# Denominators inverted per group of 250 nodes, and a shared bias folded into the experts' bias rows

**Trace summary.** One profiled execution on the slowest core, in us unless ns is written; L12 is line 12 of the kernel. 1 busy time (PEld: TensorE's weight loads), 2 busy tenths in 40 slices (PEclk: granted clock), 3 DMA queues, 4 the chain that ended last, 5 costly groups with the idle time before them and its releaser, 6 DMA issues. The chain is left out here.

```text
span 4182.0 us, 62967 instructions
## 1 busy us (share of the span) xinstructions
PE 3057.2 (73%) x15264; PEld 2475.2 (59%) x15264; DVE 3108.0 (74%) x5803; ACT 1441.0 (34%) x5685; POOL 2029.9 (49%) x2065
## 2 busy tenths in 40 slices
PE   1454367777777777777777777777748999999998
PEld 1443356556665656666666666666636777777776
DVE  9999888888888888888888888888883544444444
ACT  2232233333333333333333433433322222222222
POOL 1000177777777777777777777777720000000000
PEclk9766678888888878888888878888878888888888
DMA  3211266666666666666666666666630000000000
GB/s 106 80 66 40 73 174 175 174 175 175 174 174 174 174 174 175 175 175 175 175 175 174 175 175 174 174 175 175 174 98 13 23 15 22 16 20 20 17 20 10
DMA packets 356503, 504.62 MB, mean 121 GB/s; under 512 B 149002, under 2 KB 224300, under 8 KB 356447
## 3 DMA queue, kind: packets, MB, share of 16 engines
q0 software_dynamic: 156800, 409.93, 34.8%
q1 hardware_dynamic: 199647, 94.03, 8.2%
HBM read 574.37 MB, written 33.39 MB: 145 GB/s over the span
## 5 line engine op out<-in xcount | busy, mean ns | idle before, releaser
L638 POOL DMA_INDIRECT att_kv<-kv_rows,att_idx x1960 | 1958.2, 999 | 598.5 <-issue 582.3
L759 PE MATMUL att_sums_ps<-att_onehot,att_ev 128*128 128x128 f32 x7840 | 1290.5, 332 | 0.0
L759 PEld LDWEIGHTS att_sums_ps<-att_onehot,att_ev 128*128 128x128 f32 x7840 | 1185.6, 239 | 76.1 <-issue 72.5
L702 DVE TENSOR_TENSOR att_prod<-att_kv,att_row_ps 128x2048 f32<-128x2048 f32 x245 | 560.6, 2288 | 392.8 <-DMA att_kv<-kv_rows,att_idx 392.6
L712 DVE TENSOR_REDUCE att_raw<-att_prod 128x64 f32<-128x2048 f32 x245 | 558.6, 2280 | 0.0
L1086 POOL TENSOR_TENSOR mlp_rstd<-mlp_var,mlp_minus_half 125x2 f32<-125x2 f32 x75 | 51.9, 692 | 1002.6 <-DVE mlp_var L1126 1002.6
L665 DVE TENSOR_TENSOR att_ev<-att_kv,att_e_ps 128x512 f32<-128x512 f32 x490 | 527.1, 1076 | 8.9 <-issue 6.3
L828 ACT ACTIVATE att_ev<-att_kv,att_e_act 128x32 f32<-128x32 f32 x1960 | 442.3, 308 | 62.4 <-PE att_sums_ps L762 52.3
L800 PE MATMUL att_maxT_ps<-ident,att_rowmax 128*8 128x128 f32 x245 | 68.9, 281 | 416.5 <-DVE att_rowmax L726 416.2
L821 ACT ACTIVATE att_e_ps<-att_shifted 128x64 f32<-128x64 f32 x245 | 55.8, 228 | 889.0 <-DVE att_shifted L656 889.0
L1155 DVE TENSOR_TENSOR mlp_z<-mlp_yb_ps,mlp_pre 125x512 f32<-125x512 f32 x25 | 17.3, 692 | 383.7 <-PE mlp_yb_ps L1302 383.7
(11 more groups left out here) (190 smaller groups left out, 4547.2 us busy)
## 6 DMA issues: line engine op xcount, KB each, us to landing
att_kv<-kv_rows,att_idx POOLq DMA_INDIRECT x1960
att_q<-q_rows SPq DMA_DIRECT2D x245, 128.0 KB, 3.2
kv_rows<-order_qkv SPq DMA_DIRECT2D x48, 256.0 KB, 2.0
mlp_h<-h_rows SPq DMA_DIRECT2D x25, 250.0 KB
mlp_xr<-in_x_dram SPq DMA_DIRECT2D x25, 250.0 KB
out_dram<-mlp_res SPq DMA_DIRECT2D x25, 250.0 KB
order_h<-in_x_dram SPq DMA_DIRECT2D x6, 1024.0 KB
q_rows<-order_qkv SPq DMA_DIRECT2D x48, 128.0 KB, 1.7
```

Of the source, the lines that this page charges most:

```text
L638: pool.indirect_dma_start(out=kv[b][:, j, :], out_offset=None, in_=K.kv_dram, in_offset=bass.IndirectOffsetOnAxis(ap=idx[:, u, j:j + 1], a ...
L702: nc.vector.tensor_tensor(prod[:], kv[b][:, :, 0:D], q_ps.unsqueeze(1).to_broadcast([P, SL, D]), ALU.mult).then_inc(multiplied, 1)
L759: nc.tensor.matmul(att_ps[u % 2][:, k, :], ev[u % 2][:, j, k * P:(k + 1) * P], onehot[:, b, :], start=j == 0, stop=j == SL - 1)
```

**Starting point.**

| | before |
|---|---|
| time, median of 3 | 4183.89 us (4182.64 to 4185.94) |
| profiled execution: time | 4183.8 us |
| profiled execution: span | 4182.0 us |
| granted TensorE clock, mean over the span | 0.81 |
| busy over the span: TensorE / VectorE / ScalarE / GpSimd | 73% / 74% / 34% / 49% |
| 3200 to 4000 us: TensorE busy in each 200 us | 184 us |
| 3200 to 4000 us: VectorE busy in each 200 us | 91 to 93 us |
| 3200 to 4000 us: granted clock | 0.85 to 0.87 |

**Computes.**

```python
e = jnp.exp(scores - m[src])
denom = jax.ops.segment_sum(e, src, num_segments=nV)
w = e / denom[src]
att = jax.ops.segment_sum(w[:, :, None] * v[dst], src, num_segments=nV).reshape(nV, N * H)
pre = _layer_norm(att @ W_o + node_embeddings, ln1_g, ln1_b)
...
shared = relu(relu(x @ sW1 + sb1) @ sW2 + sb2) @ sW3 + sb3
all_out = ... einsum('ebag,ego->ebao', h, eW3) + eb3[:, None, None, :]
gates = jax.nn.softmax(x @ gW + gb, axis=-1)
topv, topi = jax.lax.top_k(gates, 2)
topw = jax.nn.softmax(topv, axis=-1)        # the two weights sum to one
gated = jnp.sum(sel * topw[:, :, None, :], axis=-1)
return shared + gated
```

**Patch.** The clamp and the reciprocal of the denominators move from `denT` (8 partitions x 6378 columns, once) to the spread denominators of each group (128 partitions x 500 columns, 25 times). The shared layer's last bias is added once on VectorE to the four experts' bias rows, and the one-row bias matmuls and their row of ones are gone.

```diff
+        rec = sb("rec", [P, 2, N], F32)
...
-            load(s_b3[:], A.s_b3.rearrange("(o n) -> o n", o=1))
+            load(s_b3[E2:E2 + 1], A.s_b3.rearrange("(o n) -> o n", o=1))
...
         def _(dve):
-            dve.wait_ge(consts, 5)
-            nc.vector.tensor_single_scalar(K.denT[:], K.denT[:], 0.5, ALU.max).then_inc(rden, 1)
-            dve.wait_ge(rden, 1)
-
-            nc.vector.reciprocal(K.denT[:], K.denT[:]).then_inc(rden, 1)
+            dve.wait_ge(consts, 4)
             dve.wait_ge(weights, WEIGHTS)
+            bias3 = e_w3[E2:E2 + 1]
+            nc.vector.tensor_tensor(bias3, bias3, s_b3[E2:E2 + 1, :].unsqueeze(1).to_broadcast([1, NE, D]),
+                                    ALU.add).then_inc(folded, 1)
...
                 if not is_int(g, 0):
                     dve.wait_ge(projected, g)
-                nc.vector.tensor_tensor(attn[:], K.attT[:, :, bass.ds(g * N, N)], den_ps[:], ALU.mult)\
+                nc.vector.tensor_single_scalar(rec[:], den_ps[:], 0.5, ALU.max).then_inc(rden, 1)
+                dve.wait_ge(rden, 2 * g + 1)
+                nc.vector.reciprocal(rec[:], rec[:]).then_inc(rden, 1)
+                dve.wait_ge(rden, 2 * g + 2)
+                nc.vector.tensor_tensor(attn[:], K.attT[:, :, bass.ds(g * N, N)], rec[:], ALU.mult)\
                     .then_inc(normed, 1)
...
             pe.wait_ge(weights, WEIGHTS)
-            pe.wait_ge(consts, 5)
-            pe.wait_ge(rden, 2)
+            pe.wait_ge(consts, 4)
+            pe.wait_ge(folded, 1)
...
-                    nc.tensor.matmul(one[:, 0, :], h2[:, nodes], s_w3[:], start=True, stop=False)
-                    nc.tensor.matmul(one[:, 0, :], ones[:, 0:TN], s_b3[:], start=False, stop=True)
+                    nc.tensor.matmul(one[:, 0, :], h2[:, nodes], s_w3[:], start=True, stop=True)
```

More of the change, by code:

```diff
@@ L914, in build_dense @@
         s_b2 = sb("s_b2", [P, 1], F32)
-        s_b3 = sb("s_b3", [1, D], F32)
+        s_b3 = sb("s_b3", [E2 + 1, D], F32)
         e_b1 = sb("e_b1", [P, NE], F32)
@@ L919, in build_dense @@
         gains = sb("gains", [P, 4, D], F32)
-        ones = sb("ones", [1, P], F32)
         minus_half = sb("minus_half", [P, NT], F32)
@@ L958, in build_dense @@
         o_ps = [pb(f"o_ps{i}", [TN, 2, D], F32) for i in range(2)]
-        weights, bias_in, consts, rden = sem("weights"), sem("bias_in"), sem("consts"), sem("rden")
+        weights, folded, consts, rden = sem("weights"), sem("folded"), sem("consts"), sem("rden")
         in_h = [sem("in_h0"), sem("in_h1")]
@@ L1073, in _ @@
         def _(pool):
-            nc.gpsimd.memset(ones[:], 1.0).then_inc(consts, 1)
             nc.gpsimd.memset(minus_half[:], -0.5).then_inc(consts, 1)
             nc.gpsimd.memset(earlier[:], 1.0).then_inc(consts, 1)
+            pool.wait_ge(consts, 2)
+            nc.gpsimd.memset(a2[E2:E2 + 1], 1.0).then_inc(consts, 1)
             pool.wait_ge(consts, 3)
-            nc.gpsimd.memset(a2[E2:E2 + 1], 1.0).then_inc(consts, 1)
-            pool.wait_ge(consts, 4)
             nc.gpsimd.affine_select(out=earlier[:], in_=earlier[:], compare_op=ALU.is_gt, fill=0.0, base=0,
@@ L1376, in _ @@
             act.wait_ge(weights, WEIGHTS)
-            act.wait_ge(consts, 5)
+            act.wait_ge(consts, 4)
             def step(g, b, more, back):
```

**Forecast.** The prediction took TensorE to set the pace inside a dense-stage group. From 4183.9 us it subtracted 28 for the bias matmuls and 12 for the start, with nothing for the reciprocals in the groups: 4144 us, between 4128 and 4164.

**Outcome.** Change in run time: -1.5%.

The changed kernel takes 4121.70 us (median of 4, 4119.62 to 4123.56) against 4184.33 us beside it: a ratio of 0.985, 95% interval 0.9833 to 0.9867.

The account below looks back on a forecast made before the run.

Parts of the forecast that it names:

- The bias matmuls: Dense-stage groups: dropping two pairs of one-row bias matmuls in each of 25 groups saves 28 us, at most 31.
- two slots of 0.63 us: TensorE, each group: time from a one-row pair's start to the expert matmuls behind it, twice; 31 us in 25 groups.
- The reciprocals: VectorE, each group: clamp and reciprocal take 3.9 us but cost nothing, the third pair's bank being free just in time.
- The start of the stage: Dense-stage start: TensorE begins near 3120, 16 us sooner, less 3.9 for the first clamp and reciprocal: 12 us gained.
- The way to slower: Feed-forward layer: late exponential makes TensorE wait, clock stays low; 2.1 us per group, 54 in all, about 4226 us; slower 0.05.

**Why the prediction was wrong.**

**The bias matmuls were undersized by almost three times.** The prediction took 28 us for them, at most 31, from the 0.63 us between the start of each one-row pair and the next matmul. Removing them alone, with nothing else, made the kernel 79.3 us faster (4104.26 against 4183.54 us): this is the main cause of the outcome. 41 us of it are direct: the stretch from the first of the experts' third-layer matmuls to the spread matmuls went from 6.15 to 4.52 us, 1.63 us in each of 25 groups. The prediction's two slots of 0.63 us are 1.26 of these; besides, each pair began 0.09 us late (0.52 us after the matmul ahead of it, where matmuls of 128 rows follow at 0.43), and the six expert instructions behind it took 0.09 us longer. The rest, about 38 us, came with TensorE's clock: the stretch at 1.2 GHz in every group shrank from 10.2 us (13.7 in every third) to 6.8, and the granted clock between 3200 and 4000 us rose from 0.86 to 0.91. That the clock would move was no term of the sum.

With the same bias matmuls on 128 rows instead of one the kernel took 4112.3 us, 70.7 us less than the kernel before. So nearly all of the cost hung on the one-row form: a pause of 0.34 us stood in front of its weight load and one of 0.33 us behind it, while with 128 rows the pair fell in step at 0.43 us. Whether the pauses or the one-row matmuls themselves kept the clock low longer was not separated. The Trainium skill ("TensorE: Matmul & The Clock Gate", section "Why this matters for your kernels") says that a single matmul of 32 rows takes the time of one with 128. No run here has 32 rows alone, but one row took 425 ns in the mean against 378 with 128, and its slot was 0.63 us against 0.43, so by the measurement a switch to a single row is not free.

**The reciprocals were said to cost nothing in the groups; where they stood, they cost 35 us.** The prediction let clamp and reciprocal hold up the gates on VectorE and with them the exponential and the Gelu table load on ScalarE, but had the first Gelu free its PSUM bank just before TensorE wants it for its third pair of feed-forward matmuls. Counted from VectorE's addition behind the previous feed-forward layer, it had the table ready at 26.9 us (3553.8 less 3526.91) and TensorE's second pair done at 27.9 us. The first time was right: the Gelu started at 26.9 us (3484.26 less 3457.34). The second was not, because it kept the old low-clock stretch: with the short one the second pair was done at 26.2 us (3483.54), and TensorE waited for the bank, 26.7 us over 21 groups. So VectorE's row of work set the group, at 39.13 us where the kernel without bias matmuls and without reciprocals in the groups has 37.5. With clamp, reciprocal and multiply moved behind the gates the kernel took 4086.7 us, 35.0 us less, with the same instructions. In a kernel that keeps the bias matmuls the estimate did hold: the reciprocals alone left the group at 40.9 us.

**The start of the stage was nearly right.** 12 us were forecast, from weights landing near 3118 us, a fold of 1.4 us, and 3.9 us for the first clamp and reciprocal. The weights landed at 3114.9 us, in an execution whose dense stage began 1.6 us earlier, the fold took 1.22 us, and clamp and reciprocal 0.68 and 3.28 us. In all the start gained 14.2 us; the reciprocals per group alone made the kernel 14.9 us faster.

**The way to slower.** The named danger was that the exponential, held up by the reciprocal, would make TensorE wait and the clock stay low through the feed-forward layer. The wait came, but the granted clock rose, and the group still got 1.8 us shorter.

The two halves of the change, the fold and the reciprocals per group, add up only when VectorE's order is right: 79.3 and 14.9 us make 94. Together they gave 62.6 us, and with the reciprocal behind the gates 96.9 us.

The two large errors had opposite signs, so the total was nearer than its terms: a gain of 79.3 us was taken for 28, and a cost of 35 us for nothing.

**What to carry to other kernels.**

A matmul that TensorE runs for a bias alone is priced by the whole stretch it stands in, pauses on both sides and the granted clock behind it included, and a one-row matmul that can't be folded away may do better on all rows. When a change speeds up the engine that sets the pace, take the waits of the others from the new pace, not from the old trace: the slack that hid 4 us of VectorE work while the bias matmuls were kept was gone without them. Work that nobody waits for yet belongs behind the step that releases another engine, here behind the gates.

**What the runs showed of the hardware that was not expected.**

- Weight loads of 128 and of 65 rows began while the matmul before was running (3468.96 against 3468.74 to 3469.17 us), but a pause of 0.33 to 0.34 us stood in front of a one-row load and in front of the load after it; the 8-row spread matmuls show the same 0.33 us in front and 0.32 us behind. The Trainium skill ("TensorE: Matmul & The Clock Gate", section "Step-by-step: what each phase is for") says that weight loads are pulled ahead of running matmuls where the row groups don't conflict or the load goes to the background weight buffer. The trace agrees for the wide ones, which ran beside a matmul of 128 rows; which of the two conditions held there, and why the loads of one and of 8 rows paused, no run shows.
- VectorE's reciprocal took 6.6 ns per column on 128 partitions (3.28 us for 500) and 6.3 on 8 (40.0 us for 6378), so its time went by columns, nearly whatever the partitions. The 25 groups have 12,500 columns in all against 6378.
- With the one-row matmuls gone, two kernels fell into the same group time to 0.03 us (37.51 and 37.54 us), one without and one with a reciprocal in the group. In both the clock fell once per group, 37.55 us apart, for 6.8 us each time in the middle groups. Whether the clock sets that group time or follows it, no run here separates.
